# Turning image rows once, through DRAM, in a deformable convolution kernel

## What was changed

The row pairs of the padded image are kept in a ring of four. Each step loads one new pair (at the start of a group, four), turns it with four transposes of 72 columns, copies the result once on ScalarE into `turned`, and stores it to a DRAM scratch. The 16 regions of XT are then read back from that scratch with four loads (one for each pair of the ring) for tiles 0 to 8, and four more for tiles 9 to 15. XT has one buffer instead of two, and the order of the pairs in it rotates, so the spread matrices hold seven blocks and are read at four offsets; the loop body covers four pairs instead of two. Strips and GpSimd's copy into them are gone. Left out of the diff below: sizes of areas, semaphores, and the renaming of an argument of each engine's step.

```diff
+SLOTS = REG_R // TILE_R
+STRIP = TILE_R * TILE_C
+CHUNK = 72
+NCHUNK = 2
+WPITCH = CHUNK * NCHUNK
+POS = WPITCH * TILE_R
+GPAIRS = PADR // TILE_R
+AHALF = 9
...
-T_AT = (1, 2, 3, 5)
+TURN_AT = 2
...
-UNROLL = 2
+UNROLL = 4
...
-        A, VS, XT = areas[0:2], areas[2:4], areas[4:6]
-        PT = areas[6].rearrange("p (s n) -> p s n", s=2)
...
+        A, VS, XT = areas[0:2], areas[2:4], areas[4]
...
+        share = sb("share", [P, 4 * C * MODES])
+        wsp = share[0:C, :].rearrange("p (a n) -> p a n", a=4)
+        turned = share[0:CHUNK, :].rearrange("p (s n) -> p s n", s=SLOTS)
...
-        strips = sb("strips", [P, PADC // TILE_C, REG_R, TILE_C])
         zero = sb("zero", [P, TOP * PADC])
-        win = sb("win", [P, 2, REG_R, PADC])
-        stg = win
+        stg = sb("stg", [P, 2, XHR, PADC])
+        win = sb("win", [P, SLOTS, TILE_R, WPITCH])
...
+        def row_pairs(g, local, phase):
+
+            ks = (0, 1, 2, 3) if isinstance(local, int) and local == 0 else (local + 3,)
+            for i, k in enumerate(ks):
+                slot = (phase + 4 - len(ks) + i) % SLOTS
+                yield slot, (GPAIRS * g + slot) % SLOTS, k, k + GPAIRS * g
+
+        def turned_by(g, local):
+
+            return local + (GPAIRS * g + 4)
...
-            def load_strips(n, q, place):
+            def load_pairs(n, phase, place):
 
                 g, local = place(n)
-                wait(sp, strips_done, n - 1)
-                sp.nop(nofuse=True)
-                src = local * (TILE_R * PADC)
-                sp.dma_start(win[:, q, :, :].rearrange("p a b -> p (a b)"),
-                             xh_d[g * P:(g + 1) * P, bass.ds(src, REG_R * PADC)]).then_inc(win_ld[q], 16)
+                for slot, buf, k, kk in row_pairs(g, local, phase):
+                    wait(sp, t_done, kk - 3)
+                    sp.nop(nofuse=True)
+                    sp.dma_start(win[:, buf, :, 0:PADC],
+                                 xh_d[g * P:(g + 1) * P, bass.ds(k * (TILE_R * PADC), TILE_R * PADC)]
+                                 .rearrange("p (r x) -> p r x", r=TILE_R)).then_inc(win_ld[buf], 16)
+
+            def store_turned(n, phase, place):
+
+                g, local = place(n)
+                for slot, buf, k, kk in row_pairs(g, local, phase):
+                    sp.wait_ge(turn_done, kk + 1)
+                    sp.nop(nofuse=True)
+                    sp.dma_start(tr_d[bass.ds(kk * POS, POS), :].rearrange("(j p r) c -> p r j c", j=NCHUNK, r=TILE_R),
+                                 turned[:, buf, :].rearrange("p (r j c) -> p r j c", r=TILE_R, j=NCHUNK)).then_inc(turn_st, 16)
+
+            def load_regions(n, phase, place, t0, t1, loaded):
+
+                g, local = place(n)
+                for slot, buf, k, kk in row_pairs(g, local, phase):
+                    pair = tr_d[bass.ds(kk * POS, POS), :]
+                    tiles = bass.AP(pair.tensor, pair.offset + t0 * STRIP * P,
+                                    [[P, BLK], [STRIP * P, t1 - t0], [1, P]])
+                    sp.dma_start(XT[slot * BLK:(slot + 1) * BLK, t0 * P:t1 * P]
+                                 .rearrange("p (t c) -> p t c", c=P), tiles).then_inc(loaded, 16)
...
+                    load_pairs(N + 1, (phase + 1) % SLOTS, place)
+                if on[1]:
+                    sp.wait_ge(turn_st, turned_by(*place(N - 1)) * 16)
+                    sp.nop(nofuse=True)
+                    if on[2]:
+                        sp.wait_ge(v_done, (N - 2) * len(VGROUPS) + 3)
+                        sp.nop(nofuse=True)
+                    load_regions(N - 1, (phase + 3) % SLOTS, place, 0, AHALF, xta_ld)
+                if on[0]:
+                    store_turned(N, phase, place)
...
+                    load_regions(N - 1, (phase + 3) % SLOTS, place, AHALF, NT, xtb_ld)
...
-                    if on[1] and r == 0:
-                        n = N - 1
-                        pool.wait_ge(win_ld[1 - q], (n - (1 - q)) * 8 + 16)
-                        wait(pool, t_done, n * 4)
-                        pool.nop(nofuse=True)
-                        nc.gpsimd.tensor_copy(strips[:, :, :, :].rearrange("p s r x -> p r s x"),
-                                              win[:, 1 - q, :, :].rearrange("p r (s x) -> p r s x", x=TILE_C))                             .then_inc(strips_done, 1)
...
-                    if on[1] and r in T_AT:
-                        k = T_AT.index(r)
-                        act.wait_ge(t_done, (N - 1) * 4 + (k + 1))
-                        if k == 0:
-                            wait(act, v_done, (N - 3) * len(VGROUPS) + len(VGROUPS))
-                        nc.scalar.activation(XT[1 - q][:, k * 512:(k + 1) * 512], pR[:, :],
-                                             ACT.Copy).then_inc(xt_done, 1)
+                    if on[0] and r == TURN_AT:
+                        g, local = place(N)
+                        for slot, buf, k, kk in row_pairs(g, local, phase):
+                            act.wait_ge(t_done, kk + 1)
+                            if isinstance(local, int) and local < 5:
+                                wait(act, turn_st, (GPAIRS * g + (4 if local else 0)) * 16)
+                            else:
+                                act.wait_ge(turn_st, (kk - 3) * 16)
+                            act.nop(nofuse=True)
+                            nc.scalar.activation(turned[:, buf, :], pR[0:CHUNK, :],
+                                                 ACT.Copy).then_inc(turn_done, 1)
...
-                        last = mm(o, sel_s[part, (i + ky) * (KS + 1) + ox, :], rhs, start=(h == 0), stop=(h == 1))
+                        last = mm(o, sel_s[part, (i + ky) * (KS + 1) + ox, turn:turn + P], rhs, start=(h == 0), stop=(h == 1))
...
-                            pe.wait_ge(xt_done, n * 4 + 4)
+                            pe.wait_ge(xta_ld, turned_by(*place(n)) * 16)
+                        if r == 3:
+                            pe.wait_ge(xtb_ld, turned_by(*place(n)) * 16)
...
-                                          XT[q][:, t * P + b * C:t * P + (b + 1) * C],
+                                          XT[:, t * P + b * C:t * P + (b + 1) * C],
...
                         last.then_inc(conv_done, 1)
-                    if on[1] and r in T_AT:
-                        n = N - 1
-                        t4 = T_AT.index(r)
-                        wait(pe, xt_done, n * 4 + t4)
-                        if t4 == 0:
-                            pe.wait_ge(strips_done, n + 1)
-                        for u in range(4):
-                            t = 4 * t4 + u
-                            last = nc.tensor.transpose(pR[:, u * P:(u + 1) * P],
-                                                       strips[:, t:t + 2, :, :].rearrange("p s r x -> p (s r x)"),
-                                                       ident[:, :])
-                        last.then_inc(t_done, 1)
+                    if on[0] and r == TURN_AT:
+                        g, local = place(N)
+                        for slot, buf, k, kk in row_pairs(g, local, phase):
+                            pe.wait_ge(win_ld[buf], (kk - buf) * 4 + 16)
+                            wait(pe, turn_done, kk)
+                            for r0, c in itertools.product(range(TILE_R), range(NCHUNK)):
+                                to = (r0 * NCHUNK + c) * P
+                                last = nc.tensor.transpose(pR[0:CHUNK, to:to + P],
+                                                           win[:, buf, r0, c * CHUNK:(c + 1) * CHUNK],
+                                                           ident[:, :])
+                            last.then_inc(t_done, 1)
...
-    sel = np.zeros((QUADS, BLK, TILE_R + KS - 1, KS + 1, REG_C // TILE_C, REG_R, TILE_C), np.float16)
+    sel = np.zeros((QUADS, BLK, TILE_R + KS - 1, KS + 1, 2 * SLOTS - 1, REG_C, TILE_R), np.float16)
     for u in range(QUADS):
         for sy in range(NSH):
             for sx in range(NSH):
                 for oy in range(TILE_R + KS - 1):
                     for ox in range(KS + 1):
-                        half, col = divmod(2 * u + ox + sx + LEFT - 1 - REACH, TILE_C)
-                        sel[u, sy * NSH + sx, oy, ox, half, oy + sy + TOP - 1 - REACH, col] = 1
-    a["sel"] = sel.reshape(P, (TILE_R + KS - 1) * (KS + 1), P)
+                        col = 2 * u + ox + sx + LEFT - 1 - REACH
+                        pair, row = divmod(oy + sy + TOP - 1 - REACH, TILE_R)
+                        sel[u, sy * NSH + sx, oy, ox, pair::SLOTS, col, row] = 1
+    a["sel"] = sel.reshape(P, (TILE_R + KS - 1) * (KS + 1), (2 * SLOTS - 1) * BLK)
     k = np.arange(TAPS)
     a["gtab"] = np.concatenate([np.broadcast_to(k // KS - 1.0, (P, TAPS)),
```

(52 more changed lines are left out.)

## The computation

```python
om = lax.conv_general_dilated(x, w_om, window_strides=(S, S), padding=[(P, P), (P, P)], ...) + b_om[None, :, None, None]
off = om[:, :2 * K2].reshape(-1, K2, 2, Ho, Wo)
mask = jax.nn.sigmoid(om[:, 2 * K2:])
...
ys = dy + (ky * D)[None, :, None, None] + base_y[None, None, :, None]
xs = dx + (kx * D)[None, :, None, None] + base_x[None, None, None, :]
vals = jax.vmap(_bilinear_sample)(x, ys, xs)
vals = vals * mask[:, None]
Oc = weight.shape[0]
out = jnp.einsum('bckhw,ock->bohw', vals, weight.reshape(Oc, -1, K2))
return out + bias[None, :, None, None]
```

## The kernel as it stood

| | before |
|---|---|
| time, median of 3 runs (lowest to highest) | 2196.22 us (2170.31 to 2239.95) |
| profiled execution | 2153.54 us, span 2151.7 us |
| PE busy | 1858.4 us (86%) |
| DVE busy | 1711.5 us (80%) |
| ACT busy | 1631.9 us (76%) |
| POOL busy | 1380.0 us (64%) |
| DMA engines, q1, share of 16 engines | 61.0%, 362.74 MB |
| chain that ended last | PE 47%, DVE 21%, issue 14%, SPq 4%, POOL 4%, DVEq 3%, ACT 3%, DMA 3% |

### One profiled run, no edit

The page is one execution under the profiler, slowest core; times in us unless marked ns, Lnnn a source line. Parts: engine busy times, 40 slices in busy tenths (PEclk is TensorE's granted clock), DMA queues, the critical chain, the costliest instruction groups (busy, mean ns, idle before and its releaser), DMA issues.

```text
span 2151.7 us, 126941 instructions
## 1 busy us (share of the span) xinstructions
PE 1858.4 (86%) x50241; PEld 1300.6 (60%) x50241; DVE 1711.5 (80%) x2942; ACT 1631.9 (76%) x2854; POOL 1380.0 (64%) x1803
## 2 busy tenths in 40 slices
PE   8566258899999999999999999999999999999995
PEld 3321036566666666666666666666666666666663
DVE  8789447688888888888888878888888888888883
ACT  0003358788888888888888888888888888888883
POOL 0000047677777777777777777777777777777771
PEclk9699769999999999999999999999999999999997
DMA  9025645566666666666666666666666666666663
GB/s 347 1 98 234 271 128 153 141 174 173 172 169 170 174 173 173 172 170 171 172 172 164 166 173 172 175 167 171 172 172 172 170 171 173 172 172 175 167 160 91
DMA packets 196550, 363.95 MB, mean 169 GB/s; under 512 B 39761, under 2 KB 122481, under 8 KB 192369
## 3 DMA queue, kind: packets, MB, share of 16 engines
q1 hardware_dynamic: 196464, 362.74, 61.0%
HBM read 159.38 MB, written 52.22 MB: 98 GB/s over the span
## 4 chain that ended last, share of the span: by engine, by line
PE 47%; DVE 21%; issue 14%; SPq 4%; POOL 4%; DVEq 3%; ACT 3%; DMA 3%; ACTq 0%; POOLq 0%
PE pV L987 14%; PE pE L966 10%; DVE big L753 9%; PE pM L1012 9%; PE pM L999 8%; SPq L421 4%; PE pR L1026 4%; DVE halves L748 3%; DVE big L711 3%; DVE big L734 2%; POOL halves L493 2%; POOL prod L484 2%; PE pM L1033 1%; ACT halves L588 1%; DMA v<-big 1%
## 5 line engine op out<-in xcount | busy, mean ns | idle before, releaser
L753 DVE COPY big<-pE 128x768 f32<-128x768 f32 x768 | 726.4, 946 | 200.5 <-PE pE L966 192.2
L493 POOL TENSOR_TENSOR halves<-prod,halves 128x300 f16<-128x300 f32 x768 | 606.0, 789 | 373.9 <-DVE halves L748 257.7
L594 ACT ACTIVATE big<-pE 128x768 f32<-128x768 f32 x768 | 635.1, 827 | 90.8 <-PE pE L966 90.0
L987 PE MATMUL pV<-big 128*32 128x144 f32 x16384 | 665.9, 291 | 8.5 <-issue 5.3
L484 POOL TENSOR_TENSOR prod<-big 128x300 f32<-128x300 f32 x768 | 560.3, 730 | 73.3
L966 PEld LDWEIGHTS pE<-big,sel_s 32*128 32x128 f16 x24576 | 322.7, 92 | 326.0 <-issue 278.6
L966 PE MATMUL pE<-big,sel_s 32*128 32x64 f16 (+1 forms) x24576 | 409.9, 203 | 126.2 <-DVE big L753 107.1
L987 PEld LDWEIGHTS pV<-big 128*32 128x32 f32 x16384 | 437.1, 109 | 57.0 <-issue 13.2
L734 DVE STREAM_TRANSPOSE big<-halves 128x384 f32<-128x384 f32 x768 | 439.5, 572 | 26.3 <-POOL halves L493 4.7
L1026 PE MATMUL pR<-ident,strips 128*128 128x128 f32 x2048 | 336.8, 287 | 2.3 <-issue 2.2
L608 ACT ACTIVATE big<-pV 128x432 f32<-128x432 f32 (+1 forms) x640 | 305.3, 477 | 41.2 <-PE pV L987 17.6
(11 more groups left out here) (73 smaller groups left out, 1220.8 us busy)
## 6 DMA issues: line engine op xcount, KB each, us to landing
v<-big SPq DMA_DIRECT2D x1536, 96.0 KB
win<-xh_scratch SPq DMA_DIRECT2D x128, 544.0 KB, 4.0
big<-xh_scratch SPq DMA_DIRECT2D x384, 136.0 KB, 2.6
xh_scratch<-win SPq DMA_DIRECT2D x32, 544.0 KB, 2.7
big<-in_x SPq DMA_DIRECT2D x16, 1024.0 KB, 16.4
x_scratch<-big SPq DMA_DIRECT2D x16, 1024.0 KB, 3.9
x1r<-x_scratch SPq DMA_DIRECT2D x128, 128.0 KB, 2.1
out<-outs SPq DMA_DIRECT2D x128, 128.0 KB, 1.8
```

The source lines that it names most:

```text
L493: nc.gpsimd.tensor_tensor(half[:, rn % 2, :, 0:SQ, 1], prod[:, rn % 2, :, :], half[:, rn % 2, :, 0:SQ, 0], ALU.subtract).then_inc(low_done, 1)
L594: nc.scalar.activation(*expanded(1 - q, r, 0), ACT.Copy).then_inc(e_act, 1)
L753: nc.vector.tensor_copy(*expanded(1 - q, r, 1)).then_inc(e_dve, 1)
L987: last = mm(pV[r % 2][b * C:(b + 1) * C, o:o + TAPC], XT[q][:, t * P + b * C:t * P + (b + 1) * C], av[:, b * NT + t, :], start=True, stop= ...
```

## On the chip

Slower: a run takes 19.0% more time than it did.

The changed kernel took 2591.52 us (median of 10 runs, 2571.74 to 2606.35) against 2199.01 us before (median of 10 runs on the same chips): slower, ratio 1.1905 with a 95% interval of 1.1843 to 1.1966. Ratios here leave out disturbed runs of the kernel before, so they differ a little from the quotient of the medians.

The account below looks back on a forecast made before the run. It took SyncE's issue queue to set the pace: a pair at 15.0 us, 1.0 us more, times 128 pairs, about 125 us over the time before, gave 2320 us, 8 in 10 between 2130 and 2500.

Parts of the forecast that it names:

- 1.0 us per pair: Main loop: a pair goes from 14.03 to 15.0 us, times 128 pairs, about 125 us more.
- added issues: SyncE's queue: eight loads into XT and one store more per pair, 0.34 to 0.63 us each, 3.1 to 5.7 us.
- saved turns: TensorE and ScalarE: 12 of 16 turns and three of four copies fewer per pair, counted as 1.2 us saved.
- the single XT buffer: XT loads: with one buffer instead of two, 1 MB of 512-byte pieces must be issued and land within half a pair.
- the queue needs 14.1 to 16.7 us per pair: SyncE's queue: about 11 us of issues and gaps per pair before, plus 3.1 to 5.7 us for nine issues.
- the queue was close to full: SyncE's queue before the change: issues of all transfers, with gaps, fill about 11 of 14.03 us per pair.

## Afterwards

### Why the prediction was wrong

The direction was right, the size and the range were not: 2320 us were forecast (2130 to 2500), 2591.52 measured. The main cause of the loss is the loop body over four row pairs on TensorE: its instructions are read again in every pass. With that loop alone the kernel before rose to 2391.79 us (ratio 1.0992, some 215 us), with it on TensorE alone to 2387.22; with it on all engines but TensorE it took 2189.68, within the 2177.18 to 2226.71 us of the kernel before. The changed kernel with a loop over two pairs took 2194.63 us, 397 less than with four.

- **The loop was not priced at all.** This is the step that failed. The forecast added 1.0 us per pair to the time before, out of added issues, saved turns and the single XT buffer; that the diff doubles the loop body got no term, though it made nearly the whole loss. The page before had what was needed. TensorE ran 50241 matmuls, and as many weight loads, with 63 instruction packets, none of them between 434 and 1170 us, so the loop over two pairs was being kept. By the matmul counts of its lines a pair of the kernel before has 388 matmuls and 388 weight loads, so two pairs have 1552 instructions. Four pairs of the changed kernel, with 376 each, have 3008, and the packets rose to 440. The Trainium skill, page "Runtime: NRT & Kernel Launch", section "Instruction fetch mechanics", gives TensorE room for 2048 instructions, refilled in blocks of 16 KiB with 256 each, and says that a taken branch to a place outside the current two blocks waits for a fetch. The traces agree with the block (the packets have 16 KB), with a wait (TensorE stands 3 to 4 us at the start of a pass), and with a room of that order, since 2048 lies between 1552 and 3008; no run narrows it further. They don't agree with two blocks: 1552 instructions, by the page's figure an estimated six blocks, went round without a packet.
- **Nine added issues per pair, at 3.1 to 5.7 us: misread, there are three, at 1.6 us.** The loads fill only the new pair's slot of XT. Without the instruction packets the two loads are issued in 0.32 to 0.33 us each and the store in 0.96. Only one load, not four, stands between the output store and the copies into v2. The term "the queue needs 14.1 to 16.7 us per pair" holds the truth by luck: with the loop over two pairs the queue set the pace, at 14.2 us, so that the transfers alone would have left the time near 2195 us and not at 2320.
- **That the queue was close to full was right, and it made the loss larger.** In the changed kernel 354 issues were longer than their like, by 0.90 us in the mean, and 352 of them stood beside an instruction packet. The kernel before has slack in the queue and lost some 215 us to the longer loop; the changed kernel has none and lost 397. With three of the twelve copies into v2 left out, its loop over four pairs cost only 231 us (2329.14 against 2098.12).
- **The 1.2 us per pair that the turns were to save are 0.4.** With a loop over two pairs, and the queue relieved by those three copies, a pair took 13.65 us, against 14.06 before. Of four groups of turns in a pair only one stood on the chain of waits before, for 0.60 us (`1003.87 0.60 PE pR L1026 x4` in that chain); that the others ran while TensorE would have waited for VectorE's copies out of pE is a reading of the chain that no run tried. With all twelve copies the queue hides even the 0.4.
- **The single XT buffer, which the forecast counted as a cost, was next to none.** In 1200 us of the main loop of the changed kernel TensorE waited for the loads from the DRAM scratch for 5.6 us, and SyncE's queue for the buffer to come free for 5.3 us.

### What to carry to other kernels

When a change lengthens a loop's body, count the instructions of the busiest engine in it, and look at the instruction queue on the page: a loop that was kept here showed no packets while it ran. A queue that issues all transfers is an engine like any other: add up its issues per step before adding to it, since once it is full it hides every saving elsewhere and passes every disturbance on. Take a gain in busy time only as far as the work stands on the chain of waits.

### What the runs showed of the hardware

Instruction packets of one engine come with longer issues on another: 352 of 354 long issues of SyncE in the changed kernel, longer by 0.90 us in the mean, overlapped a packet, and where the kernel before had no packets (450 to 1150 us) it had no long issue. Why an issue is held wasn't tried. The page "Runtime: NRT & Kernel Launch" of the Trainium skill, in the section named above, calls the cost of crossing into a new block mostly hidden; here it wasn't: the loop over four pairs cost some 215 us with slack in the queue and 397 where it was full.

TensorE's clock falls at the start of a pass, which makes the pause cost more than the wait itself. Windows of the changed kernel before, in and after a pause (sum of busy us of PE, PEld, DVE, ACT, POOL; then granted clock, DMA share, GB/s):

```profile
1249.00:1254.00 5.00, 4.25 (x163) 2.99 (x154) 4.27 (x9) 4.39 (x8) 3.58 (x5) 1.00 0.65 163
1254.00:1258.00 4.00, 0.54 (x16) 0.24 (x8) 2.30 (x5) 1.67 (x3) 2.67 (x4) 0.98 0.47 129
1258.00:1261.50 3.50, 2.25 (x55) 1.60 (x56) 1.68 (x3) 0.82 (x1) 0.83 (x2) 0.50 0.49 130
```

TensorE was busy for 0.54 of 4.00 us; then the clock was granted at 0.50, that is 1.2 GHz, and 32 matmuls took 0.83 us where they had taken 0.53. Over the whole kernel the same 48729 matmuls kept TensorE busy for 1902.8 us with the loop over four pairs and for 1703.2 with two (granted clock 0.859 and 0.947). What part of the 397 us is the clock's, and not the wait's, was not separated.

A loop over two pairs is not always kept, either: with only the other engines at four pairs there were 107 packets, where the kernel before had 63, and six pairs of its first group took 22 to 24 us, where the others took about 14. What decides this stays open.
